# Unread 128x512 products on TensorE in the first of eight jobs of a two-layer decoder kernel

**Profile.** The page is one execution under the profiler, slowest core; times in us unless marked ns, Lnnn a source line. Parts: engine busy times, 40 slices in busy tenths (PEclk is TensorE's granted clock), DMA queues, the critical chain, the costliest instruction groups (busy, mean ns, idle before and its releaser), DMA issues.

```text
span 769.3 us, 14434 instructions
## 1 busy us (share of the span) xinstructions
PE 629.9 (82%) x5234; PEld 417.7 (54%) x5234; DVE 529.2 (69%) x1429; ACT 401.0 (52%) x906; POOL 141.4 (18%) x193
## 2 busy tenths in 40 slices
PE   2545576678999899999998999899989998888685
PEld 2223244445666566657665767576656664555342
DVE  4744576848787888787878787878788777453201
ACT  2324233526665656565665566556656564454242
POOL 6312201010202120211211122112120212111111
PEclk9655678869999999999999999999999999999698
DMA  9234010011001200020003000300030000000000
GB/s 262 69 106 141 29 26 29 1 35 56 29 2 35 62 19 12 16 82 2 29 1 96 2 29 1 96 1 29 3 89 9 29 2 7 1 1 1 8 0 8
DMA packets 35945, 28.01 MB, mean 36 GB/s; under 512 B 3801, under 2 KB 32481, under 8 KB 35874
## 3 DMA queue, kind: packets, MB, share of 16 engines
q1 hardware_dynamic: 35154, 25.65, 11.2%
q10 hardware_dynamic: 720, 1.44, 0.6%
HBM read 19.73 MB, written 7.34 MB: 35 GB/s over the span
## 4 chain that ended last, share of the span: by engine, by line
PE 56%; DVE 19%; ACT 12%; issue 5%; POOL 5%; DMA 1%; SPq 0%; POOLq 0%; ACTq 0%; DVEq 0%
PE pY L1569 12%; PE pS L727 7%; PE pT L802 6%; PE pT L727 5%; PE pG L817 4%; PE pZ L1539 4%; PE pS L791 3%; ACT hh L1625 3%; DVE x L1290 3%; PE pZ L1541 3%; PE pZ L1540 3%; PE pG L727 2%; POOL rstd L1478 2%; DVE pt L1222 2%; PE pG L765 2%
## 5 line engine op out<-in xcount | busy, mean ns | idle before, releaser
L1569 PE MATMUL pY<-hh,w2e 128*128 128x256 f32 x512 | 162.9, 401 | 0.0
L1625 ACT ACTIVATE hh<-pZ,cols 128x256 f32<-128x256 f32 x256 | 121.4, 474 | 75.9 <-PE pZ L1541 75.6
L1720 POOL TENSOR_TENSOR acc<-acc,ym 128x256 f32<-128x256 f32 x64 | 47.2, 737 | 314.9 <-DVE ym L1683 314.9
L1036 ACT CAST pt<-pT 128x512 f16<-128x512 f32 x96 | 56.1, 585 | 64.1 <-PE pT L802 64.1
L1539 PE MATMUL pZ<-x6h,w1e 128*128 128x256 f16 x256 | 72.1, 282 | 19.0 <-ACT hh L1625 15.7
L1569 PEld LDWEIGHTS pY<-hh,w2e 128*128 128x128 f32 x512 | 79.0, 193 | 11.7 <-issue 3.8
L1207 DVE TENSOR_REDUCE mx<-pS 128x8 f32<-128x512 f32 x96 | 66.0, 688 | 24.4 <-PE pS L791 24.1
L1222 DVE TENSOR_TENSOR pt<-pT,pt 128x512 f16<-128x512 f32 x96 | 65.5, 683 | 18.5 <-ACT pt L1036 18.0
L817 PE MATMUL pG<-vb,pt 128*64 128x36 f16 x768 | 54.8, 192 | 20.8 <-DVE pt L1222 13.1
L1541 PE MATMUL pZ<-x6h,w1e 128*128 128x256 f16 x256 | 70.9, 277 | 0.0
L1540 PE MATMUL pZ<-x6h,w1e 128*128 128x256 f16 x256 | 70.8, 277 | 0.0
(11 more groups left out here) (204 smaller groups left out, 1183.2 us busy)
## 6 DMA issues: line engine op xcount, KB each, us to landing
k_scratch<-kh SPq DMA_DIRECT2D x48, 128.0 KB, 1.8
ks<-k_scratch SPq DMA_DIRECT2D x96, 64.0 KB, 2.0
sx<-in_x SPq DMA_DIRECT2D x16, 128.0 KB, 3.0
stage<-in_w1e SPq DMA_DIRECT2D x8, 256.0 KB, 3.5
w2e<-in_w2e SPq DMA_DIRECT2D x8, 256.0 KB, 4.5
xT<-in_xT SPq DMA_DIRECT2D x8, 128.0 KB, 2.3
cT<-in_cT SPq DMA_DIRECT2D x8, 128.0 KB, 2.5
x<-in_x SPq DMA_DIRECT2D x8, 128.0 KB, 2.6
```

Source lines behind the costliest of these rows:

```text
L1569: nc.tensor.matmul(down_bank(k), k.w2e[:, cols], k.hh[:, e % 2, j, :], start=(j == 0), stop=(j == EB - 1)).then_inc(k.down_b, 1)
L1625: nc.scalar.activation(k.hh[:, e % 2, j, :], up_bank(k), ACT.Relu, bias=k.cols[:, B1COL + b:B1COL + b + 1]).then_inc(k.up_read, 1)
```

**Timings so far.**

| | before |
|---|---|
| median of 3 runs | 771.83 us (771.61 to 775.64) |
| the profiled execution | 771.1 us, span 769.3 us, mean granted clock 0.918 |
| TensorE busy (products / weight loads) | 629.9 us (82%) / 417.7 us (54%) |
| VectorE, ScalarE, GpSimd busy | 529.2 us (69%), 401.0 us (52%), 141.4 us (18%) |
| chain that ended last, by engine | PE 56%; DVE 19%; ACT 12%; issue 5%; POOL 5%; DMA 1% |

**Task.**

```python
    x = _layernorm(x + _L0_attn_ref(x, ...))             # 16 heads of 8, causal, shaped: beta*att + alpha*Id - gamma*MC
    x = _layernorm(x + _L0_xattn_ref(x, ctx_1024, ...))  # 16 heads of 8, on the context
    x = _layernorm(x + _L0_ffn_ref(x, ...))              # ternary weights, int8-like activations, depthwise conv, silu
    x = _layernorm(x + _L1_attn_ref(x, ...))             # one head of 128, rotary
    x = _layernorm(x + _L1_xattn_ref(x, ctx_1024, ...))  # 16 heads of 8, on the context
    x = _layernorm(x + _L1_ffn_ref(x, ...))              # one-head attention, then 8 experts of 128->512->128, all weighted
    return x
```

**Modification.** A helper `run_up(count)` issues `count` products of the 128x128 bf16 identity with the causal mask, repeated to 512 columns, into the bank `pY`. Nothing reads them, and they wait for nothing. It does so for job 0 alone, and stands in the TensorE program in front of the wait of nearly every piece: one before each of the three pieces of an attention step, and two to eight elsewhere. By the source these are 36 in the three multi-head attentions, 32 in the two single-head ones, 24 in `queries`, 14 in `output`, and 50 elsewhere, 156 in all. The job's own products, their order and all other engines' programs stay as they are.

```diff
+    def run_up(count):
+
+        if J.n == 0:
+            for _ in range(count):
+                mm(k.pY[:], k.identb[:], k.causalb[:, None, :].to_broadcast([P, HEADS // 2, S]), True, True)
+
...
         for i in range(STEPS + 2):
             if i >= 2:
                 yield J.at(f"mha{m}", STEP * i - 0.4)
+                run_up(1)
                 attend(m, i - 2)
             if i < STEPS:
                 yield J.at(f"mha{m}", STEP * i)
+                run_up(1)
                 scores(m, i)
             if 1 <= i <= STEPS:
                 yield J.at(f"mha{m}", STEP * i + 0.1)
+                run_up(1)
                 transpose_probs(m, i - 1)
 
     def single_head(n, wo, scores_at):
         yield J.at(f"sha{n}", scores_at)
+        run_up(6)
...
         yield J.at(f"sha{n}", scores_at + 2.0)
+        run_up(4)
         pe.wait_ge(k.s_exp[s], J.times(2, n + 1))
         transpose_tiles(k.sp[s], T_[:, 0:ST])
         yield J.at(f"sha{n}", scores_at + 2.9)
+        run_up(3)
...
         yield J.at(f"sha{n}", scores_at + 3.9)
+        run_up(3)
         pe.wait_ge(k.copy_done[s], J.copied(f"so{n}"))
         project_tiles(k.w(wo), k.oT, T_[:, 0:ST])
 
     def queries(m, place, name, src, count):
 
         yield J.at(place)
+        run_up(8)
         pe.wait_ge(k.ln_done[s], J.times(5 * TS, count))
         transpose_tiles(src, G_[:, 0:ST])
         yield J.at(place, 1.0)
+        run_up(2)
         pe.wait_ge(k.copy_done[s], J.copied(name))
         project(f"q{m}", k.xT, S_[:, 0:ST])
         yield J.at(f"spread{m}")
+        run_up(2)
         spread_queries(m)
 
     def output(m):
 
         yield J.at(f"o{m}")
+        run_up(4)
         pe.wait_ge(k.attn_out[s], TS * J.times(3, m + 1))
         transpose_tiles(k.om[:, own(s)], G_[:, 0:ST])
         yield J.at(f"y{m}")
+        run_up(3)
         pe.wait_ge(k.copy_done[s], J.copied(f"o{m}"))
         project_tiles(k.w(f"o{m}"), k.oT, T_[:, 0:ST])
 
...
+    run_up(2)
     pe.wait_ge(k.base_done[s], J.times(1, 1))
     spread_queries(0)
     yield from multi_head(0)
...
     yield J.at("xq")
+    run_up(8)
     pe.wait_ge(k.xq_done[s], J.times(TS, TS))
     transpose_tiles(k.xq[:, own(s)], G_[:, 0:ST])
     yield J.at("conv")
+    run_up(4)
     conv(0)
     yield J.at("conv", 3.7)
+    run_up(2)
     conv(1)
     for i in range(TS):
         yield J.at("conv", 6.0 + 3.7 * i)
+        run_up(4)
         hidden_T(i)
         yield J.at("conv", 7.0 + 3.7 * i - 0.3 * i)
+        run_up(2)
         down_ternary(i)
 
     yield J.at("x3")
+    run_up(8)
...
     yield J.at("rope")
+    run_up(2)
...
     yield J.at("x5")
+    run_up(8)
...
     yield J.at("x6")
+    run_up(4)
```

**After the run.** Run time went down by 0.59%.

The kernel took 769.64 us (median of 20 executions, 766.9 to 773.49) against 773.6 us for the kernel before (median of 20, 771.61 to 777.29). The ratio is 0.9941 (close to that of the means, 769.5 and 774.1 us), 95% interval 0.9928 to 0.9954: faster by 0.6%, about 4.6 us. The forecast was 765 us from 771.83, 6.8 us less.

The account below looks back on a forecast made before the run. No engine is full in the first job's stretch; a chain of waits alternating TensorE with VectorE and ScalarE bounds it. Gains of about 6 and perhaps 6 us, less 5, net about -7 from 771.83: 765 us, 80% range 757 to 775.

Parts of the forecast that it names:

- That wide products raise the clock, and that the end moves with the stages of the first job: First job's stretch: added work brings mostly the high clock, and the end moves with it, net about -7 us; 0.68 faster.
- about 6 us: From 40 to 80 us: 19.3 us of TensorE work at 0.50 gives 8.7 us when scaled, about 6 on the chain.
- stayed at 1.00 through attention: After rising around 88 to 92 us, the clock was said to stay at 1.00 with TensorE 3.14 of 4 busy.
- perhaps 6 more: Low-level parts of 20 to 40 and 100 to 160 us: a higher clock gains perhaps 6 us more.
- exposed products in the attention steps cost 5 us: Two products per step, before scores and transposes, lie on the chain: 0.21 us each in 12 steps, costing 5 us.
- The rival: Clock stays low in attention; 24 exposed products cost 0.41 us each, 10 us, giving 781 us; chance of slower 0.14.

**Why the prediction was right in direction and too large.**

The main cause: the wide products keep TensorE at its high level (granted clock 1.00 instead of 0.78 to 0.83) from about 105 to 185 us, where the first two jobs overlap, and that stretch (from the first job's third layer norm to the second job's) shrank from 82.7 to 78.3 us in the profiled executions. With the products only from the convolution sublayer on, the kernel takes 0.9939 of the time before; with all except the convolution's 26 it takes 0.9997. With all 156 products but 16 columns each it takes 1.0009 at a profiled clock of 0.912, so it is the clock and not their places that pays. The clock also tells executions of one program apart: with all except the convolution's products, two executions took 768.3 and 768.4 us at a mean clock of 0.953, and ten took 772.8 us or more at 0.945 or less.

- **That wide products raise the clock, and that the end moves with the stages of the first job: right.** The mean granted clock went from 0.918 to 0.949 in the profiled executions, and the time to 0.9941 (0.9928 to 0.9954).
- **Term of the sum: "about 6 us" from a higher clock in the first job's attentions at 40 to 80 us: wrong.** There I expected mostly the high level, because TensorE would be nearly always busy. In the profiled execution of the kernel after it was busy for 15.20 and 15.70 of 20 us at a clock of 0.67 and 0.51, and an attention step of the first job went from 3.74 to 4.75 us. The same program up to there got 0.89 and 0.67 in the profiled execution of the kernel with the early products alone (both attentions and the convolution), and even then the third layer norm came only 0.9 us earlier, at 104.61 instead of 105.46 us. That kernel took 1.0006 (0.9988 to 1.0023): nothing net, instead of 6 us less what the exposed products cost. By these two executions two things were wrong: the clock does not come reliably there, and where it comes, the added products take back most of what it gives. The faulty inference was from one place where a fully busy stretch of 4.00 us ended with a higher clock to stages that are four fifths busy. And that the clock "stayed at 1.00 through attention" was read from the row of 136 to 140 us alone. In the kernel before it was 0.79 from 126 to 155 us, and at its low level from 148 us on, with products of probabilities and values still to come at 148.67 and 152.73 us:

```profile
148.00:152.00 4.00, 2.71 (x24) 2.31 (x25) 2.11 (x8) 1.24 (x3) 0.00 (x0) 0.50 0.00 0
152.00:156.00 4.00, 2.32 (x23) 1.60 (x22) 2.13 (x10) 0.74 (x2) 0.70 (x1) 0.50 0.00 0
```

- **Term: "perhaps 6 more" from 20 to 40 and 100 to 160 us: the place that pays, taken together with its costs.** Nearly the whole gain is here: 4.4 us net in the stretch from 105 to 188 us of the profiled executions, with the cost of the added products already in it. From 20 to 40 us nothing came in that execution (0.63 against 0.62); with the early products alone it was 0.74 there.
- **Term: exposed products in the attention steps cost 5 us: not confirmed as a net loss.** They do lie in the chain, at 0.54 us each at the low level instead of the 0.41 I took for it (the sum used 0.21, for the high level, where six in a row took 1.30 us). Yet without the 36 products of the steps the kernel took 0.9949 (0.9929 to 0.9968), no better. It reached the first job's third layer norm at 104.24 us instead of 109.00, but its clock from 126 to 155 us was 0.80 instead of 1.00, and from that norm to the second job's it took 81.8 us instead of 78.3. So the products of the steps cost about what they bring; these are single executions.
- **The rival, that the clock stays low in attention (and the time goes to 781 us; 771.83 and 10 are 782): half true.** It held mostly for the first two attentions in one profiled execution (0.67 and 0.51), less in another (0.89 and 0.67), and not for the third; and its price of 10 us did not show, as the early part alone was neutral.
- **Not foreseen: the parts do not add up.** Products from the first job's third layer norm on alone gave 1.0015, the convolution's alone 0.9985; their product is 1.0000, and both together gave 0.9939 (0.9916 to 0.9962). The late products cost time themselves: with them the stretch between the two norms took 85.3 us at a clock of 0.91, 83.2 at 0.94 and 78.3 at 1.00, and without any 82.7 at 0.81. With the late ones alone the clock was still 0.65 from 104 to 108 us, where they begin, and fell again to 0.50 at 148 us; with the convolution's in front it was 1.00 at these places. Ending the products before the third attention gave 0.9966. An unbroken high level is not needed, as the kernel without the products in the attention steps has the gain at 0.80 from 126 to 155 us; but a clock of 0.91 or 0.94 over the stretch was not enough to pay for all of the late products.

The Trainium skill, page "TensorE: Matmul & The Clock Gate", section "What's actually happening", says that the activity window which sets the clock is free-running and is not reset when a kernel starts. The traces fit that, though no run here sets the timing by itself: the same work was followed by a fall in one execution and by none in another. With everything but the convolution's products the clock fell at 150.6 us; in the 4 us before, TensorE did the same 59 products, 2.78 us of work at 1.00, as at the same place of the kernel with the products from the convolution on, where the clock stayed up. The first kernel's row comes first:

```profile
146.50:150.50 4.00, 2.78 (x59) 2.18 (x60) 3.72 (x10) 2.20 (x6) 0.00 (x0) 1.00 0.00 0
144.00:148.00 4.00, 2.78 (x59) 2.18 (x60) 3.72 (x10) 2.19 (x6) 0.00 (x0) 1.00 0.01 4
```

Left open: what decides when the clock falls. By their times, the first of these two kernels lost the gain in ten executions of twelve, and the second in none of six (766.62 to 770.11 us). That a high clock handed over by the convolution is what the late products need rests on which parts were there, and on the clocks of one profiled execution each; the clock at the handover was not set by itself.

**What to carry to other kernels.**

Unread products cost time where they stand in the chain, so they pay only where the clock they hold gives back more; here neither half did (1.0006 early, 1.0015 late), and the convolution's and the late ones joined did (0.9939). So read the granted clock in steps of a few microseconds, find where it rises by itself, and begin just ahead of that place; here 0.6% was reached without the first 45 of the 156. Test such a change with many executions: two single profiles of a 0.6% gain (about 4.6 us) differed by 0.3 us, and the other way.

**What the runs showed of the hardware.**

- A stretch that is mostly busy can stay at the low level: from 60 to 80 us TensorE was busy for 15.70 of 20 us at a granted clock of 0.51. A stretch that is less busy can keep the high one: 2.68 of 4 us from 136 to 140 us, at 1.00. In the first case the level was low before, in the second it was high; the busy share alone does not tell the level. It also depends on it, as the same work takes longer at the low level (four transposes 1.06 us against 0.58).
- The same program up to 80 us was granted 0.67 and 0.51 in one execution and 0.89 and 0.67 in another (40 to 60 and 60 to 80 us).
- A mean clock does not tell the time of two different kernels. All products but the convolution's had 0.945 and no gain; products from the convolution on had 0.940 and the whole gain (profiled executions). Where the clock is high, and how many added products it has to pay for (130 against 111), differ between the two.
- 156 products of 16 columns took 183 ns each in the records and moved the time by +0.09% (-0.09 to +0.28%).
- One fall of the clock in the steady part cost about 2 us: 18.5 us instead of 16.4 us for the stretch around 416 to 422 us. Another cost less: between two layer norms of a job that are 25.5 us apart without a fall, this execution took 27.6 us, and that of the kernel before, with its fall between 338 and 344 us, 26.6.
